# Adding up the four expert rows of every token on TensorE for all sixteen blocks, where VectorE had added them for five

### What is the reference?

```python
E, K, H, I = 32, 4, 128, 96                        # x: 16 x 256 x 128
x = x + ga * _L0_attn_ref(h, ...)
h = _layernorm(x) * (1 + cb) + sb
scores = sigmoid(h @ gate_w.T)
_, topk_ids = top_k(scores + e_bias, K)
topk_w = take_along_axis(scores, topk_ids); topk_w /= sum(topk_w)
combine = zeros(T, E).at[arange(T)[:, None], topk_ids].add(topk_w)
a = silu(einsum('th,ehi->tei', h, w1)) * einsum('th,ehi->tei', h, w3) * combine[:, :, None]
x = x + gb * einsum('tei,eih->th', a, w2)
```

### Which lines change?

The function that chose the engine of each block is gone. TensorE forms the sum of all sixteen blocks in the same way as it did for eleven, with the same four PSUM banks in turn, and VectorE takes each sum from PSUM, multiplies it by the gate and adds it to `X`. Loads, stores and the order of the blocks stay as they were.

```diff
-        def summed_on_pe(b):
-            return b % 3 != 2
...
             pe.wait_ge(s["xg_ev"], XSTEPS)
-            n = 0
             for b in range(NB):
-                if summed_on_pe(b):
-                    pe.wait_ge(s[f"g_rows{b}"], 16)
-                    if n >= 4:
-                        pe.wait_ge(s["acc_s"], n - 4 + 1)
-                    for k in range(TOPK):
-                        last = pe.matmul(bank(n % 4, SEQ), ident[:, :], G[b][:, :, k, :], start=(k == 0), stop=(k == TOPK - 1))
-                    last.then_inc(s["ks_pe"], 1)
-                    n += 1
+                pe.wait_ge(s[f"g_rows{b}"], 16)
+                if b >= 4:
+                    pe.wait_ge(s["acc_s"], b - 4 + 1)
+                for k in range(TOPK):
+                    last = pe.matmul(bank(b % 4, SEQ), ident[:, :], G[b][:, :, k, :], start=(k == 0), stop=(k == TOPK - 1))
+                last.then_inc(s["ks_pe"], 1)
...
-            n = m = 0
             for b in range(NB):
                 o = acc[b % 4]
-                if summed_on_pe(b):
-                    dve.wait_ge(s["ks_pe"], n + 1)
-                    dve.tensor_tensor(o, bank(n % 4, SEQ).rearrange("p (t d) -> p t d", t=TPB),
-                                      gates[1][:, b:b + 1, :].to_broadcast([P, TPB, D]), ALU.mult).then_inc(s["acc_s"], 1)
-                    n += 1
-                    dve.wait_ge(s["acc_s"], n)
-                else:
-                    g = G[b]
-                    dve.wait_ge(s[f"g_rows{b}"], 16)
-                    dve.tensor_tensor(g[:, :, 0:2, :], g[:, :, 0:2, :], g[:, :, 2:4, :], ALU.add).then_inc(s["sum_s"], 1)
-                    dve.wait_ge(s["sum_s"], 3 * m + 1)
-                    dve.tensor_tensor(o, g[:, :, 0, :], g[:, :, 1, :], ALU.add).then_inc(s["sum_s"], 1)
-                    dve.wait_ge(s["sum_s"], 3 * m + 2)
-                    dve.tensor_tensor(o, o, gates[1][:, b:b + 1, :].to_broadcast([P, TPB, D]), ALU.mult).then_inc(s["sum_s"], 1)
-                    m += 1
-                    dve.wait_ge(s["sum_s"], 3 * m)
+                dve.wait_ge(s["ks_pe"], b + 1)
+                dve.tensor_tensor(o, bank(b % 4, SEQ).rearrange("p (t d) -> p t d", t=TPB),
+                                  gates[1][:, b:b + 1, :].to_broadcast([P, TPB, D]), ALU.mult).then_inc(s["acc_s"], 1)
+                dve.wait_ge(s["acc_s"], b + 1)
                 dve.tensor_tensor(tok(X, b, 0, TPB), tok(X, b, 0, TPB), o, ALU.add).then_inc(s["acc_ready"], 1)
```

More of the change, by code:

```diff
@@ L275, in build @@
             xt_pe xt_ev gu_pe sg_act a_dve at_pe at_act y_pe y_ev xg_ev yz yst0 yst1 yst2 yst3 yst4 yst5 pad_ready pad_done settled
-             acc_s sum_s acc_ready ost0 ost1 ost2 ost3 ks_pe scat0 scat1 scat2 scat3 scat4 scat5 scat6 scat7 h2_copies""".split()
+             acc_s acc_ready ost0 ost1 ost2 ost3 ks_pe scat0 scat1 scat2 scat3 scat4 scat5 scat6 scat7 h2_copies""".split()
         names += [f"g_rows{i}" for i in range(len(G))]
```

### What does the profiler show before the change?

How to read it: one execution, slowest core, us unless ns; L and a number is a source line. 1 busy time by engine, 2 the same in 40 slices (tenths; PEclk the granted TensorE clock), 3 DMA queues, 4 the chain that set the end, 5 groups by cost and what they waited for, 6 DMA issues and landing times.

```text
span 595.4 us, 16399 instructions
## 1 busy us (share of the span) xinstructions
PE 490.7 (82%) x4570; PEld 392.2 (66%) x4571; DVE 442.0 (74%) x1500; ACT 329.3 (55%) x757; POOL 395.1 (66%) x633
## 2 busy tenths in 40 slices
PE   2479999999999989788887733489568999999996
PEld 0246666666666666676666632378567999899885
DVE  5888888888798867586888987447436666666677
ACT  1247887888888966565555533256335666544400
POOL 6477666666676542367777777777777777777650
PEclk9589999999999999989889875599869999999989
DMA  7999900000000000711111129655755545444877
GB/s 210 310 312 284 252 0 1 0 0 0 0 0 2 3 1 3 233 51 61 61 56 60 57 90 127 191 166 168 109 155 162 145 139 147 136 133 130 305 283 246
DMA packets 85298, 71.35 MB, mean 120 GB/s; under 512 B 11009, under 2 KB 78824, under 8 KB 85240
## 3 DMA queue, kind: packets, MB, share of 16 engines
q1 hardware_dynamic: 67384, 48.04, 29.8%
q0 software_dynamic: 8192, 17.84, 9.0%
q10 hardware_dynamic: 9664, 4.79, 2.7%
HBM read 41.12 MB, written 32.66 MB: 124 GB/s over the span
## 4 chain that ended last, share of the span: by engine, by line
PE 45%; DVE 16%; issue 13%; SPq 9%; ACT 5%; DVEq 4%; DMA 4%; another core or an unknown queue 1%; ACTq 1%; POOL 0%; POOLq 0%
PE PS L1151 8%; PE PS L1173 6%; SPq L495 5%; PE PS L1216 5%; PE PS L1228 5%; PE PS L1125 3%; PE PS L1154 3%; SPq L464 3%; DVE yidx L1965 3%; PE PS L1178 2%; ACT hid L882 2%; PE PS L1202 2%; PE PS L1411 2%; DVEq L371 2%; PE PS L1134 1%
## 5 line engine op out<-in xcount | busy, mean ns | idle before, releaser
L807 POOL DMA_INDIRECT ys<-YQ,yidx x128 | 122.6, 958 | 44.0 <-issue 34.5
L791 POOL DMA_INDIRECT xs<-YQ,posi x112 | 108.8, 971 | 44.3 <-issue 39.9
L1557 DVE TENSOR_TENSOR L<-PS,BIAS 128x768 f32<-128x768 f32 x128 | 116.4, 950 | 26.7 <-PE PS L1154 23.8
L855 ACT ACTIVATE PR<-L 128x768 f32<-128x768 f32 x128 | 105.7, 841 | 37.9 <-DVE L L1557 37.4
L1963 DVE SCALAR_TENSOR_TENSOR YQ<-PS,tag,YQ 128x128 f32 x192 | 67.3, 351 | 63.9 <-DVE yidx L1965 34.5
L1411 PE MATMUL PS<-BIAS,V 128*128 x384 | 77.0, 346 | 5.3 <-issue 3.2
L1411 PEld LDWEIGHTS PS<-BIAS,V 128*128 128x128 f32 x384 | 63.7, 196 | 13.7 <-issue 13.7
L1029 ACT ACTIVATE L<-PS 128x384 f32<-128x384 f32 x48 | 23.5, 490 | 79.2 <-PE PS L1411 71.6
L1151 PE MATMUL PS<-YQ 32*128 32x256 f32 x512 | 61.5, 435 | 5.7 <-DVE L L1557 4.6
L1151 PEld LDWEIGHTS PS<-YQ 32*128 32x128 f32 x512 | 29.8, 186 | 22.2 <-issue 15.6
L1228 PE MATMUL PS<-w2s,hid 128*128 128x128 f32 x256 | 33.6, 286 | 12.3 <-ACT hid L882 12.3
(11 more groups left out here) (320 smaller groups left out, 1120.4 us busy)
## 6 DMA issues: line engine op xcount, KB each, us to landing
PR<-xs SPq DMA_DIRECT2D x192, 72.0 KB
xs<-pad_row SPq DMA_DIRECT2D x1, 4608.0 KB, 25.6
xs<-pad_row SPq DMA_DIRECT2D x57, 72.0 KB, 20.3
YQ<-ys SPq DMA_DIRECT2D x8, 512.0 KB, 7.0
dist_rep<-dist_row SPq DMA_DIRECT2D x4, 768.0 KB, 7.7
X<-in_x ACTq DMA_DIRECT2D x4, 512.0 KB, 6.4
BIAS<-dist_rep SPq DMA_DIRECT2D x4, 512.0 KB, 7.4
gates<-mod_rows SPq DMA_DIRECT2D x2, 1024.0 KB, 9.3
```

Of the source, the lines that this page charges most:

```text
L791: pool.indirect_dma_start(out=xs, out_offset=bass.IndirectOffsetOnAxis(ap=posi[j][:, t * TOPK + k:t * TOPK + k + 1], axis=0), in_=ROWS[j][ ...
L807: pool.indirect_dma_start(out=ys, out_offset=bass.IndirectOffsetOnAxis(ap=yidx[:, n:n + 1], axis=0), in_=YQ[:, n * D:(n + 1) * D], in_offs ...
L855: act.activation(PR[u % 4][:, :], L[u % 2][:, :], ACT.Exp).then_inc(s["exp_done"], 1)
L1557: return dve.tensor_tensor(L[u % 2][:, :].rearrange("p (j w) -> p j w", j=2), PS[:, at:at + 2, 0:HW], BIAS[:, u, :].rearrange("p (j w) -> ...
```

### How fast was the old version?

| | before |
|---|---|
| median of 3 runs | 599.92 us (598.98 to 603.5) |
| the profiled execution | 597.17 us, its span 595.4 us |
| mean granted TensorE clock | 0.923 |
| TensorE matmul busy | 490.7 us, 82% of the span |
| VectorE busy | 442.0 us, 74% |
| ScalarE busy | 329.3 us, 55% |
| GpSimd busy | 395.1 us, 66% |

### Faster or slower?

New time over old: 1.0119, so slower.

| | before | after |
|---|---|---|
| median of 17 runs each, same chips | 599.98 us (596.21 to 609.24) | 607.11 us (602.98 to 614.21) |
| ratio of the times | | 1.0119, 95% interval 1.0094 to 1.0145 |
| the profiled execution | 597.17 us, span 595.4 us | 603.33 us, span 601.6 us |
| mean granted TensorE clock | 0.923 | 0.923 |
| TensorE matmul busy | 490.7 us | 501.2 us |

The kernel is slower by 1.19%, about 7.1 us (5.6 to 8.7 us by the interval). TensorE gained 10.5 us of busy time and VectorE lost 4.4 us. Two runs, the one at 614.21 us and one of the four of the last experiment, were in a slower state of the chip and stand outside the ratios. A ratio is an estimate with an interval, and need not be the exact quotient of the two medians beside it.

A forecast was written before the change was run, and what follows sets the result against it. TensorE was taken as the limit of the last stretch: six sums as before, nine more at 1.72 us (15.5 us), so the last sum starts 6.6 us later; 599.92 + 6.6 = 606.5 us, range 602.5 to 609.5 us.

The forecast's parts named there:

- TensorE becomes the limit, at 1.72 us a sum: Last 25 us: TensorE limits the whole stretch; nine more sums after the first six take 15.5 us.
- The four banks in turn never hold TensorE up: PSUM exchange in the sums: VectorE needs about 0.9 us a block, less than TensorE's 1.72 us pitch.
- Before, the load ends the stretch, and ahead of that wait neither engine sets the end: End of the kernel before: TensorE waits 1.61 us for block 15's rows, starting their sum at 590.17 us.
- The last load no longer holds the end: Block 15 after the change: rows landed near 590.1 us, its sum starts at about 596.8 us.
- What VectorE is spared lies in time that it would spend waiting: VectorE in the last stretch: the five pairs of additions removed lie in time spent waiting for TensorE.
- The size, 6.6 us: Whole kernel: the last sum starts 6.6 us later, so the time rises from 599.92 to 606.5 us, 1.1% more.
- the six first sums need 11.2 us: Start of TensorE's sums: six run without a gap from 570.31 to 581.48 us, partly at clock 0.52, as before.
- The other side that the prediction named: First sums start earlier or at full clock, last load sets the end, about 600 us; chance within 1% 0.38.

The follow-up runs named there:

- the last experiment: Changed kernel, but VectorE still does additions and product of its five blocks, TensorE's sums of these unread: 607.2 us (4 runs), ratio 1.0101 to the kernel before.

### Why was the prediction right?

**The main cause.** The change moves five of sixteen sums to TensorE, which needs 1.73 us for each, and makes TensorE the limit of the stretch. In the changed kernel TensorE runs all sixteen sums without a gap, 27.64 us on the chain of waits; before, TensorE had time left and waited 1.61 us for the last load, which had set the end, level with VectorE. The kernel took 1.0119 times as long (interval 1.0094 to 1.0145). With only half of each sum's matmuls, everything else as changed, the ratio to the kernel before was 0.9987 (0.9949 to 1.0026): it is the time of the matmuls that costs. The cost also follows the number of sums. Counted from VectorE's last row number to its last addition, the tail was 18.85 us with eleven sums on TensorE, 18.7 with twelve, 20.5 with fourteen and 23.95 with sixteen, in one trace of each. From fourteen to sixteen that is 1.73 us a sum, and the whole difference of 5.1 us is about three sums. So about two of the five moved sums were free, by this count; thirteen sums were not run.

**"TensorE becomes the limit, at 1.72 us a sum."** Right; the sums of the changed kernel follow each other by 1.73 us. By the Trainium skill, "FP8 and Floating Point Precision", section TensorE Precision Notes, a true float32 matmul goes through the array four times. From that, with one column in each cycle assumed and 2.4 GHz for the granted clock of 1.00, an estimate for a sum is 4 matmuls x 256 columns x 4 / 2.4 GHz = 1.71 us, and the trace agrees with its 1.73 us.

**"The four banks in turn never hold TensorE up."** Right. No wait of TensorE appears between its sums, as VectorE takes 0.88 us for its two instructions on a block.

**"Before, the load ends the stretch, and ahead of that wait neither engine sets the end."** Right about the load, wrong about VectorE. In the trace before, VectorE worked without a break from 574.15 us to 592.14 us, and the sum of block 15 was ready for it at 592.20 us, so VectorE's own work ended within 0.06 us of the path of the load. This did not spoil the forecast, because the change took work off VectorE; a change that only made TensorE's sums or the last load earlier would have gained no more than about 0.06 us, as VectorE's rows say; none was run.

**"The last load no longer holds the end."** Right. Block 15 landed 15.9 us after the last row number in the trace before; the changed kernel began that sum about 21.1 us after it (596.4 - 575.3) and waited for no load.

**"What VectorE is spared lies in time that it would spend waiting."** Right. It holds for the changed kernel: with TensorE making all sixteen sums and VectorE doing its five blocks as before as well, the tail was 23.94 us, against 23.95 us in the changed kernel, and VectorE's waits for TensorE were 4.6 us in the place of 10.1 us. The 4.4 us by which VectorE's busy time fell bought nothing.

**The size, 6.6 us.** The measured time rose by about 7.1 us (5.6 to 8.7 us), so the forecast of 6.6 us lies inside the interval; that the loss is over 1% is likely and not certain, as the interval begins at 0.94%. That the number came this close is in part luck, as one term is not a fixed one: the sum took over from the trace before that the six first sums need 11.2 us, in part at a granted clock of 0.52. In the profiled execution of the changed kernel the clock was 1.00 there; its first sum began 4.76 us ahead of the last row number in place of 3.92 us (574.23 - 570.31), and six sums took 10.4 us (13.81 us for eight, 570.54 to 584.35). That is 0.8 + 0.8 us less, and the cost of the change in that pair of traces is 5.1 us rather than 6.6.

Before the change a low clock there was hidden by the load and by VectorE; after it, it would be paid in full. As long as in the trace before, it would bring the cost to 5.1 + 1.6 = 6.7 us. As long as in the trace with halved sums, where the first eight sums took 9.0 us in place of 8 x 0.86 = 6.9 us and began 3.91 us ahead of the last row number, it would bring it to 5.1 + 0.9 + 2.1 = 8.1 us. Both are estimates. How often an execution has it isn't known: of the six profiled here, two had it (the kernel before, and the one with halved sums).

The other side that the prediction named, first sums that start earlier or run at the full clock, thus occurred in the trace of the changed kernel, but it did not bring the time back to about 600 us: the cost was still 5.1 us. And it did not need VectorE to stop reading the same rows: the kernel in which VectorE made its five sums as well began its sums as early (4.78 us ahead) and had the full clock too. The 5.1 us of the pair of traces lies below the interval of the measured times (5.6 to 8.7 us); a low clock in some executions would fill the gap, and that is argued and not shown.

**What stays open.** The kernel with twelve sums on TensorE was timed at 0.9953 (0.9916 to 0.999) of the one before, though its tail was shorter by only 0.15 us. Nothing in the changed stretch explains those 2.8 us.

### What carries over to other kernels?

When work moves from one engine to another in a pipelined stretch, multiply the receiving engine's pace by the number of blocks and set the end against the event that ends the stretch now, here the landing of the last load: the slack was one to two sums of 1.73 us (1.61 us of waiting with the low clock, about 3.5 us, or 5 x 1.73 less 5.1, with the full one), and five were moved. Taking load off an engine that then waits 0.84 us a block for the other gains nothing, whatever its busy time shows. Read each engine's rows for gaps as well as the chain that ended last: VectorE had none before the change, and the chain, which shows one path only, did not name it. Where the stages ahead vary by more than the effect between executions, measure the stretch in each trace from the last event ahead of the change, not from the start of the span.

### What did the runs show of the hardware?

The granted clock of TensorE in the same stretch of the same program text is not the same in every execution: in the two microseconds around its first sums it was 0.52 in the kernel before and 1.00 in the changed one, and 0.50 for 6 us in the kernel with halved sums, as its windows show (start and end, then us, busy us and counts of PE, PEld, DVE, ACT and POOL, then PEclk, DMA share, GB/s):

```profile
575.00:577.00 2.00, 1.98 (x9) 1.98 (x10) 0.94 (x5) 0.00 (x0) 1.67 (x2) 0.50 1.02 414
577.00:579.00 2.00, 2.00 (x6) 1.57 (x6) 1.15 (x6) 0.00 (x0) 0.25 (x1) 0.50 1.04 412
579.00:581.00 2.00, 2.00 (x6) 1.62 (x5) 1.47 (x7) 0.00 (x0) 0.08 (x1) 0.50 0.72 287
581.00:583.00 2.00, 2.00 (x10) 1.72 (x10) 1.90 (x6) 0.00 (x0) 1.70 (x2) 0.97 0.30 102
```

That is the level of 1.2 GHz in the place of 2.4 GHz. TensorE had been idle for part of the steps just before, but so it had in executions that kept the full clock. The window of 564 to 566 us, first of the kernel before, which then fell to the low clock, and then of the kernel in which VectorE made its five sums as well, which did not, shows nearly the same:

```profile
564.00:566.00 2.00, 0.57 (x6) 0.39 (x5) 1.52 (x8) 0.21 (x1) 1.42 (x2) 1.00 1.04 426
```

```profile
564.00:566.00 2.00, 0.60 (x6) 0.41 (x4) 1.52 (x8) 0.34 (x1) 1.39 (x3) 1.00 1.04 424
```

What makes the difference is not shown. The low clock cost nothing in the two kernels that had it, as TensorE still waited for the last load afterwards (1.61 and 0.54 us).

The last step ahead of the sums, which none of these kernels changes, ended at different times: VectorE's last row number started between 573.3 and 580.6 us in the six traces.
